# 608 places in place of 640 for each bucket and table, and the units read by ranges of partitions

**Profiler page.** One profiled execution on the slowest core, in us unless ns is written; L12 is line 12 of the kernel. 1 busy time (PEld: TensorE's weight loads), 2 busy tenths in 40 slices (PEclk: granted clock), 3 DMA queues, 4 the chain that ended last, 5 costly groups with the idle time before them and its releaser, 6 DMA issues. The chain is left out here.

```text
span 3619.0 us, 81958 instructions
## 1 busy us (share of the span) xinstructions
PE 2719.4 (75%) x18617; PEld 1866.1 (52%) x18617; DVE 2612.4 (72%) x9603; ACT 2105.2 (58%) x5074; POOL 1649.2 (46%) x1677
## 2 busy tenths in 40 slices
PE   0140488788888887878888878885766199999999
PEld 0020366555566655556566555554655066666666
DVE  0281699999999999999999999997999821111111
ACT  0000488888888888888888888887888100000000
POOL 0060477777777777777777777772000000000000
PEclk9965799999999999999999999996567599999999
DMA  5757344444444454444554445544555176666765
GB/s 82 265 153 280 97 119 119 121 121 117 116 120 119 121 121 120 113 121 118 121 121 119 118 117 117 121 112 119 150 150 152 56 313 241 265 267 252 283 240 206
DMA packets 484201, 559.26 MB, mean 155 GB/s; under 512 B 257984, under 2 KB 469105, under 8 KB 471184
## 3 DMA queue, kind: packets, MB, share of 16 engines
q1 hardware_dynamic: 361995, 416.54, 40.2%
q10 hardware_dynamic: 68261, 93.53, 7.1%
q0 software_dynamic: 53856, 48.03, 4.6%
HBM read 414.16 MB, written 143.70 MB: 154 GB/s over the span
## 5 line engine op out<-in xcount | busy, mean ns | idle before, releaser
L741 POOL DMA_INDIRECT msg_tab<-msg,target x1600 | 1566.5, 979 | 507.5 <-issue 358.6
L807 PE MATMUL ps_rows<-window,dst_t 128*128 128x168 bf16 x4800 | 479.7, 261 | 278.3 <-DVE msg L1058 277.8
L1785 PE MATMUL ps_prop<-chunk,y_parts 125*96 125x504 fp8e4 (+1 forms) x3000 | 622.4, 367 | 0.0
L911 ACT ACTIVATE gate<-ps_gate,adapt_cw,edge_cols 125x48 f32<-125x48 f32 x1600 | 515.7, 399 | 111.4 <-DVE adapt_cw L1094 92.0
L807 PEld LDWEIGHTS ps_rows<-window,dst_t 128*128 128x128 bf16 x4800 | 401.5, 108 | 329.9 <-DVE msg L1058 326.5
L1082 DVE TENSOR_SCALAR code_hot<-code_iota,code_in 128x400 bf16<-128x400 f16 x1800 | 516.6, 322 | 0.0
L1785 PEld LDWEIGHTS ps_prop<-chunk,y_parts 125*96 125x96 f16 x3000 | 361.2, 123 | 237.2
L1088 DVE SCALAR_TENSOR_TENSOR junk_z<-free_idx,ztype,ps_rows 125x119 bf16<-125x119 f32 x1600 | 459.6, 333 | 0.2 <-DVE ztype L1070 0.2
L1813 DVE TENSOR_TENSOR t<-ps_node,yn 125x192 f32<-125x192 f32 (+1 forms) x65 | 22.7, 350 | 586.4 <-PE ps_node L1763 586.4
L1797 ACT ACTIVATE sums_t<-ps_prop 96x500 f32<-96x500 f32 (+1 forms) x65 | 36.9, 567 | 697.2 <-PE ps_prop L1785 697.2
L933 ACT ACTIVATE off_code<-code_iota,code_in 128x400 bf16<-128x400 f16 x600 | 340.4, 667 | 146.5 <-DVE hi_in L766 146.5
(11 more groups left out here) (223 smaller groups left out, 4213.7 us busy)
## 6 DMA issues: line engine op xcount, KB each, us to landing
chunk<-counts SPq DMA_DIRECT2D x55, 3150.0 KB, 10.4
dst_keys<-dst_rows SPq DMA_DIRECT2D x200, 250.0 KB
parts_in<-msg_tab SPq DMA_DIRECT2D x400, 125.0 KB, 2.2
msg_tab<-zeros ACTq DMA_DIRECT2D x40, 1225.0 KB, 25.1
hi_keys<-hi_rows SPq DMA_DIRECT2D x200, 244.1 KB
counts<-slab ACTq DMA_DIRECT2D x200, 200.0 KB
attr<-in_edge_attr_dram SPq DMA_DIRECT2D x200, 156.2 KB
msg_tab<-msg,target POOLq DMA_INDIRECT x1600
```

The lines of the kernel that those rows point to most:

```text
L741: p.indirect_dma_start(msg_tab[i], bass.IndirectOffsetOnAxis(ap=target[:, par, i:i + 1], axis=0), msg[:, par, i, :], None).then_inc(scatte ...
L807: m = t.matmul(ps_row[:, g, GW * (i % RB):GW * (i % RB + 1)], dst_t[:, par, TE * i:TE * i + P], window[:, par, k, :], start=(k == 0), stop ...
L911: m = a.activation(gate[:, par, i, 0:H], ps_gate[0:TE, H * i:H * i + H], ACT.Identity, bias=adapt_cw[:, par, i:i + 1], scale=cw_c[:, bass. ...
L1785: m = t.matmul(ps[0:2 * H, n % BANKS, 0:w], y_parts[:, s % 2, j, :], source[:, :, j, :], start=(j == 0), stop=(j == LO - 1))
```

**Starting point.**

| what | before |
|---|---|
| median of 3 runs | 3618.09 us (3615.92 to 3622.46) |
| the profiled execution's own time | 3621.94 us |
| its span, first to last instruction | 3619.0 us |
| VectorE busy, whole span | 2612.4 us (72%) |
| TensorE matmul busy, whole span | 2719.4 us (75%) |
| first message scattered | 416.1 us |
| first unit's subtraction starts | 2475.1 us |
| DMA, whole span | 559.26 MB, mean 155 GB/s |

**Task.**

```python
h = relu(layernorm(x))
gate = silu(edge_attr @ W1.T + b1) @ W2.T + b2
gate = gate + sum(emb[atom_z[src]] * (emb[atom_z[dst]] @ adaptW.T))
msg = gate * h[dst] * (cw * mj)[:, None]          # one row for each edge
agg = segment_sum(msg, src, num_segments=N)       # the sum that the change touches
tot = segment_sum(mj, src, num_segments=N)
x = x + layernorm(h + agg / clip(tot, 1e-8)) * gamma + beta
# second layer: five rounds of h = 0.2 * (normalized adjacency @ h) + 0.8 * x
```

**Change tried.** Each bucket of a table gets 608 rows, 32 times 19, in place of 640. A unit is then 2,432 places, 19 tiles in place of 20, and ScalarE makes the one-hot matrices of 5 tiles in place of 6; VectorE's share stays at 14. A unit is still read by four transfers, one for each table, but a table's 608 rows now go into 32 partitions of their own in runs of 19 rows (3,800 B), where before 640 rows went into all 128 partitions in runs of 5 rows (1,000 B). The clearing of the tables covers 238 rows per partition in place of 250, which is five pieces for each table in place of six.

```diff
--- before.py
+++ after.py
@@ -30,7 +30,7 @@
 GW = H + 1 + NEL
 ACC_ROWS = 6400
 MW = H + 2
-CAP = 5 * P
+CAP = 608
 TAB_ROWS = LO * CAP
 NTAB = HT
 K = 5
@@ -202,8 +202,9 @@
             cols_ready, row_mm, row_copied, angle, sined = (sem("cols_ready"), sem("row_mm"), sem("row_copied"), sem("angle"),
                                                             sem("sined"))
             zeroed, bucket_ready, bucket_mm = sem("zeroed"), sem("bucket_ready"), sem("bucket_mm")
+            CLEARED = -(-TAB_ROWS // P)
             zero_cols = ACC_ROWS // P * (H + 1)
-            zero_pieces = [(c, min(c + zero_cols, TAB_ROWS // P * MW)) for c in range(0, TAB_ROWS // P * MW, zero_cols)]
+            zero_pieces = [(c, min(c + zero_cols, CLEARED * MW)) for c in range(0, CLEARED * MW, zero_cols)]
             rows_of = (src_c, dst_c, hi_c)
             WEIGHTS = 12
             with nc.allow_non_contiguous_dma(reason="weights of a few KB, transposed once"), nc.Block() as block:
@@ -288,7 +289,7 @@
                     def clear(first_table, end_table):
                         for table in msg_tab[first_table:end_table]:
                             for c, end in zero_pieces:
-                                a.dma_start(table[0:TAB_ROWS, :].rearrange("(p r) f -> p (r f)", p=P)[:, c:end],
+                                a.dma_start(table[0:CLEARED * P, :].rearrange("(p r) f -> p (r f)", p=P)[:, c:end],
                                             zeros[:, 0:end - c]).then_inc(zeroed, 16)
                     a.wait_ge(padded, 3)
                     a.dma_start(xn[:, :, :], x.rearrange("(j p) f -> p j f", p=TE)).then_inc(loaded_nodes, 16)
@@ -600,8 +601,8 @@
     def psum(name, shape):
         return mine.enter_context(nc.psum_tensor(name, shape, F32))
 
-    TILES = CAP // P
-    UNIT = HT // 2 * TILES
+    UNIT = HT // 2 * CAP // P
+    SHARE = P // (HT // 2)
     WIDE = 14
     UNITS = 2 * LO
     RING = 3
@@ -721,8 +722,8 @@
                 sp.wait_ge(unit_mm, u - RING + 1)
             j = u // 2
             for n in range(HT // 2):
-                sp.dma_start(parts_in[:, u % RING, 0, n * TILES:(n + 1) * TILES, :].rearrange("p t f -> p (t f)"),
-                             msg_tab[u % 2 * (HT // 2) + n][j * CAP:(j + 1) * CAP, :].rearrange("(p t) f -> p (t f)", p=P)
+                sp.dma_start(parts_in[n * SHARE:(n + 1) * SHARE, u % RING, 0, :, :].rearrange("p t f -> p (t f)"),
+                             msg_tab[u % 2 * (HT // 2) + n][j * CAP:(j + 1) * CAP, :].rearrange("(p t) f -> p (t f)", p=SHARE)
                              ).then_inc(unit_in[u % RING], 16)
 
     def upper(a):
```

**Predicted.** The prediction took VectorE to set the unit stage's pace and the clearing of tables to bound the setup: 10 + 5 = 15 us off 3618 gives 3603 us, with a range of 3593 to 3611.

**Effect.** Run time stayed within half a per cent, down by 0.19%.

| what | before | after |
|---|---|---|
| median, 20 runs each, taken together | 3617.66 us (3609.75 to 3624.85) | 3611.12 us (3602.42 to 3622.40) |
| ratio to before, 95% interval | | 0.9981 (0.9974 to 0.9988) |
| span of the profiled execution | 3619.0 us | 3609.0 us |
| first load of the edge stage issued (end of setup) | 386.4 us | 379.3 us |
| from there to the first unit's subtraction (edge stage) | 2088.7 us | 2088.2 us |

The kernel became 6.5 us faster by the medians, 4 to 9 us by the interval, where 15 us were forecast; 3611.12 us lies just above the forecast range, which ended at 3611. By the two traces the setup gave 7.1 us and the unit stage only 3.0 us; the other two stages kept their length to within 0.7 us.

The account below looks back on a forecast made before the run.

Parts of the forecast that it names:

- the two subtractions of a unit shorten by 52 ns each and the comparison stays: Unit stage, VectorE: subtractions go from 1,000 to 950 elements, an estimated 52 ns less each; the 1084 ns comparison is unchanged.
- these 10 us reach the end because VectorE sets the pace: Unit stage: VectorE, busy 49.35 of 50 us, sets the pace, so 0.10 us a unit gives 10 us for 100 units.
- A busy share of 49.35 in 50 us: Unit stage: VectorE's busy time, against matmuls 39.41, ScalarE 43.06 and a DMA share of 0.55; taken as VectorE setting the pace.
- VectorE's waits for reads, 10 of them after the first unit: Unit stage: the prediction noted VectorE waiting 11 times for a unit's read, 6 us beyond the first wait of 20.1.
- the reads don't get slower, because their runs are longer and the DMA share was 0.55: Unit stage reads: runs of 3,800 B in place of 1,000 B and a DMA share of 0.55 speak against later landing.
- The way to the other side that the prediction named: Unit stage: reads into 32 partitions land 0.3 us later, the ring of three no longer hides them, 3633 us; slower 0.04.
- its price of 30 us: Unit stage: the loss forecast if each unit's read lands 0.3 us later, giving 3633 us in all.
- the clearing bounds the setup and 5 us go with it: Setup: clearing the tables bounds the core; 2.5 MB less is 6 us at 386 GB/s, of which 5 us were counted.
- The early half of the clearing: Setup: half is cleared early; it seems to hold up a needed transfer, but less surely than the late half.
- the edge stage and the second layer stay: Edge stage, about 2,060 us, and second layer: both keep their work and their time.

**Why the prediction was right in the setup and wrong in the unit stage.**

The main cause of the small outcome: of the 10 us of work that VectorE saved in the unit stage (the reading back and summing of the 100 units), most came back as waits for reads. Three units have room in SBUF, and a unit's read is issued only when TensorE has ended the unit three before, so each slot turns in a loop: VectorE's three steps, TensorE's matmuls, four issues, landing. Over 97 turns in the trace of the changed kernel this loop, from VectorE's first step to the landing of the slot's next unit, took 9.8 us in the mean, against 9.7 us of VectorE's own work for three units; in the kernel before it was 9.7 us against 10.0. It varies from turn to turn, and where the loop is the longer one VectorE waits. VectorE's waits beyond the first unit rose from 6.0 to 12.0 us, and to 14.4 us in a second trace of the changed kernel; the stage fell from 344.4 us only to 341.4 and 343.3 us. With a fourth slot VectorE did not wait once after the first unit: the stage of the kernel before took 336.0 us and that of the changed kernel 325.4 us, so the 10.5 us came through in these traces, and the changed kernel ran in 3586.55 us.

Step by step:

- That the two subtractions of a unit shorten by 52 ns each and the comparison stays: right. They fell from 1193 and 1192 to 1142 and 1141 ns, the comparison stayed at 1084 ns.
- That these 10 us reach the end because VectorE sets the pace: this step failed. Of its 10 us, 3.0 arrived in the one trace and 1.1 in the second. A busy share of 49.35 in 50 us was read as VectorE alone setting the pace; that stretch is the highest of its neighbours, and over 280 us it was 273.84. VectorE's waits for reads, 10 of them after the first unit, were in the prediction already, and they were the sign that the loop was nearly as long as VectorE's work. A faster VectorE has less work behind which the loop can hide. With VectorE, ScalarE and TensorE at 19 tiles and the read of 20 left as it was, the kernel gained 5 us (2 to 8), and 13.6 us of waits came up.
- That the reads don't get slower, because their runs are longer and the DMA share was 0.55: this failed too. The share did fall, to 0.50, but the median from issue to landing rose from 2.2 to 2.5 us. The loop is paid in latency, and the share told only of rate. With the new read alone, at 640 places, the kernel was slower by 8 us (1.0014 to 1.0032 of before) and the stage longer by 8.2 us.
- The way to the other side that the prediction named, reads landing 0.3 us later, thus came true in its condition, but its price of 30 us, 0.3 us for each of 100 units, was too high. The lateness is met once in a turn of three units, so an estimate is up to 10 us; with the new read alone, which landed 0.4 us later (2.6 us), it is up to 13 us, and 8 us were measured. A longer issue fits this: with each table's partitions spread over all 128 the four issues of a unit took 0.69 us more, which by one turn in three units gives up to 23 us, and the stage grew by 9.7 us, from 343.3 to 353.0 us.
- That the clearing bounds the setup and 5 us go with it: right in the mechanism, too small in size. The edge stage's first load was issued 7.1 us earlier, and 8.4 us in the second trace; the four traces with 608 places have it at 377.7 to 379.3 us, the four with 640 at 384.2 to 386.4 us. The early half of the clearing was the doubtful one, and it seems to count: the first store of the node tables was issued at 293.5 us in place of 297.6, so 4.1 us were won by then, and the rest, 3.0 us, after it. No run parted the two halves.
- That the edge stage and the second layer stay: right, 2088.7 and 2088.2 us, 799.6 and 800.2 us. But over the eight traces of this study, with the same work in it, the edge stage took between 2076 and 2089 us, so single executions can differ by ten us without any part of the change, and the parts are summed by stages here.

The sum by stages of the two traces: 7.1 us from the setup and 3.0 us from the unit stage, where the prediction had 5 and 10; the medians have 6.5 us for the whole. By the runs that tested the parts alone it is 7 us from the setup, 5 from VectorE's shorter work and 8 lost to the later landing, which gives 4 us. The medians behind the 5 and the 8 have intervals of about 3 us either way, and two effects on one loop need not add, so this is not sharp.

TensorE's clock has a part in the loop. At a granted clock of 1.00 (2.4 GHz) the 19 matmuls of a unit took 1.6 us, at 0.50 (1.2 GHz) 2.5 us. In the trace of the changed kernel 77 of the 97 turns had matmuls nearer the lower level: there the loop took 9.9 us in the mean, more than VectorE's 9.7, and 23 of these turns ended in a wait. In the other 20 it took 9.2 us, less than VectorE's work, and 2 ended in a wait (in the second trace 28 of 75 and 1 of 22). So most waits come where the lower level lengthens the loop. But the clock does not make the difference between the two kernels: in the kernel before 67 of 97 turns were nearer the lower level, the loop took 9.8 us there, still less than VectorE's 10.0, and only 4 ended in a wait. The new read alone had 352.6 us at a granted clock of 0.66 over the stage, the kernel before 344.4 us at 0.65. No run held the clock at one level, so what it costs in us is not shown.

Two statements of the Trainium skill bear on the landing. The Trainium skill, page "DMA: Bandwidth & Descriptors", section "Anatomy of one DMA — SWDGE (gpsimd) path", has for a transfer that GpSimd issues a fixed cost of about 2 us beside a part that goes with the bytes. These reads are issued on SyncE's queue, and no run here has them on GpSimd's, but the size is near: 125 KB landed 2.2 us after the issue, and the reads with 5% fewer bytes landed later, at 2.5 us, and not earlier. The Trainium skill, page "SBUF — State Buffer", section "Door 1: The DMA port swizzle", says that a transfer's bandwidth goes by how many of the 16 ports its partitions reach, and by its table 32 neighbours reach 8. By that rule the read spread over all 128 partitions would land earlier. The trace shows it only when counted from the end of the issue, 1.9 against 2.1 us; from its start both took 2.5 us, as the issue took longer. Why the new read lands later is left open: run length and the number of runs for each table changed together, and the issue of the spread read changed as well.

**What to carry to other kernels.**

Where an engine is busy about 98% of the time (here 273.84 of 280 us) and still waits a few times for its input, measure the turn of the buffer before making that engine faster: its own work for as many units as there are slots, against its steps, the consumer, the issue and the landing in a row. Take the consumer at the clock that it mostly gets, here 2.5 us for TensorE's matmuls and not 1.6. Where the two were equal within a few per cent, as here, most of the gain went into waits, and another slot (here from memory that only an earlier stage uses) was worth 24 us of the changed kernel's median beside the 7 of the change itself. The DMA share, 0.55 and then 0.50, said nothing of the latency that such a turn pays.

**What was not expected of the hardware.**

- A read of 32 partitions in runs of 3,800 or 4,000 B landed in 2.5 to 2.6 us, one of 128 partitions in runs of 1,000 B in 2.2 us, at nearly the same bytes, while the DMA engines' share fell.
- Writing to every fourth partition in place of 32 neighbours raised the issue of a transfer on SyncE's queue from 421 to 594 ns. Counted from the end of the issue, such a read landed about 0.2 us sooner.
